# The attention bias as an identity matmul, the residual as one VectorE operation from PSUM, y loaded ahead of text, and new slots in the plans

### What is the reference?

```python
h = tok_ref(x, ...)                        # 32 images, 196 patches of 768, LayerNorm, @ W + bias, LayerNorm
h = concatenate([h, txt], axis=1)          # 196 + 77 = 273 positions of 256
h = h + attn_ref(_layernorm(h), ...)
h = h + ffn_ref(_layernorm(h), ...)        # silu(x @ wg.T) * (x @ wu.T) @ wd.T, hidden 768

# attn_ref, on every second position:
x_sub = x[:, ::2] * rsqrt(mean(x[:, ::2] ** 2) + EPS) * g_norm
x_proj, gate = split(einsum('bld,ed->ble', x_sub, w_in) + b_in, 2, axis=-1)
def step(h, xt):
    h = jnp.tanh(h * A + xt[:, :, None] * Bm)      # h: batch x 256 x 64
    y = h @ c_sum + Dv * xt
    return (h, y)
out = ys * silu(gate)
out = einsum('bld,ed->ble', out, w_out) + b_out    # b_out is the attention bias of the title
out = jnp.repeat(out, 2, axis=1)[:, :L]            # each result is added to two positions
```

### What was edited?

The attention bias is added on TensorE: one more matmul for each half of the PSUM bank multiplies a 112x112 identity by the broadcast bias rows. VectorE then adds the bank, repeated twice, to res in one operation of 112x1024; the tile attn, its semaphore, the VectorE addition of 112x512 and the GpSimd addition of 112x1024 are gone. In text passes the loads of y are issued ahead of the text loads. All tables have new slots. A smaller scratch area for DMA descriptors is asked for.

```diff
     "image": dict(
-        shrink=(0, 0, 1, 2, 3, 5, 6, 7), turn=(8, 9, 11, 11, 11, 14, 14, 15), attend=(16, 17), average=(24, 28),
-        embed=(20, 20, 22, 22, 23, 24, 25, 27, 28, 28, 29, 32), ... finish=(8, 9), raw_patch=(8, 8,
-        10, 12, 12, 14, 14, 17, 17, 17, 18, 20, 22, 22), raw_means=(23,), ...
-        attn_bias=(19,), res_stats=(22,), ... raw_shift=(34,), x_low_part=(46,), ...
-        normalise=(44, 44, 44, 51, 55, 55, 55)),
+        shrink=(0, 0, 0, 1, 2, 4, 4, 6), turn=(7, 9, 9, 10, 13, 13, 14, 14), attend=(16, 16), average=(23, 27),
+        embed=(17, 18, 20, 21, 21, 24, 25, 26, 27, 28, 28, 32), ... finish=(6, 9), raw_patch=(10, 10,
+        10, 11, 13, 14, 16, 16, 16, 16, 16, 17, 17, 17), raw_means=(18,), ...
+        res_stats=(21,), ... raw_shift=(43,), x_low_part=(46,), ...
+        normalise=(42, 44, 44, 47, 54, 54, 54), residual=(20,)),
     "text": dict(
-        shrink=(4, 4, 7, 7, 8, 8, 8, 9), attend=(13, 17), turn_fx=(31, 33), ffn_gate=(35, 38, 40, 45, 49, 51),
-        ffn_up=(35, 41, 44, 45, 49, 53), turn_xa=(17,), project=(20, 22, 34, 38), finish=(10, 12), attn_bias=(19,),
-        res_stats=(24,), res_variance=(26,), res_shift=(28,), fx_low_part=(35, 35), ln_stats=(11,), ln_shift=(15,),
-        x_low_part=(38,), ...
+        shrink=(4, 4, 5, 8, 8, 11, 13, 15), attend=(19, 21), turn_fx=(31, 32), ffn_gate=(35, 37, 40, 48, 49, 53),
+        ffn_up=(36, 41, 44, 48, 52, 53), turn_xa=(24,), project=(24, 25, 34, 43), finish=(15, 17), res_stats=(26,),
+        res_variance=(27,), res_shift=(29,), fx_low_part=(34, 35), ln_stats=(19,), ln_shift=(22,), x_low_part=(46,),
+        ... residual=(25,)),
...
 POOL_ORDER = {
     "image": (
-        ("gating", 0), ("residual", 0), ("res_rsqrt", 0), ... ("normalise", 6),
-        ("act_low_part", 4), ("act_low_part", 5)),
+        ("gating", 0), ("res_rsqrt", 0), ... ("act_low_part", 4), ("act_low_part", 5),
+        ("normalise", 6)),
...
 def sync_body
+            if post:
+                sp.wait_ge(y_wr, (q + 1) * 64)
+                ... (the two loads of yT, moved from below)
             if pre and not image:
                 ... (the four text loads)
-            if post:
-                sp.wait_ge(y_wr, (q + 1) * 64)
-                ...
 vector_body
-            def attn_bias():
+            def residual():
                 dve.wait_ge(attn_ps, q + 1)
-                if due(q):
-                    dve.wait_ge(res_done, q)
-                dve.tensor_tensor(attn[:, :, :], P[0][0:PT, :].rearrange("p (k d) -> p k d", k=2),
-                                  rows[:, 3, :].unsqueeze(1).to_broadcast([PT, 2, D]), ALU.add).then_inc(attn_done, 1)
+                dve.wait_ge(res_ld, (q + 1) * 16)
+                both = res[:, :, :].rearrange("p (a k) d -> p a (k d)", a=2)
+                dve.scalar_tensor_tensor(both, P[0][0:PT, :].unsqueeze(1).to_broadcast([PT, 2, 2 * D]), 1.0, both,
+                                         ALU.mult, ALU.add).then_inc(res_done, 1)
 gpsimd_body
-            def residual():
-                gp.wait_ge(res_ld, (q + 1) * 16)
-                gp.wait_ge(attn_done, q + 1)
-                both = res[:, :, :].rearrange("p (a k) d -> p a (k d)", a=2)
-                gp.tensor_tensor(both, both, attn[:, :, :].rearrange("p k d -> p (k d)").unsqueeze(1)
-                                 .to_broadcast([PT, 2, 2 * D]), ALU.add).then_inc(res_done, 1)
 tensor_body, average(0) and turn_fx(0)
-                        pe.wait_ge(attn_done, q + 1)
+                        pe.wait_ge(res_done, q + 1)
 attend
                     mm = pe.matmul(P[0][0:PT, k * D:k * D + D], zT[:, j, k * PT:k * PT + PT], out_w[:, j, :],
-                                   start=(j == 0), stop=(j == DB - 1))
+                                   start=(j == 0), stop=False)
+                mm = pe.matmul(P[0][0:PT, k * D:k * D + D], cst[0:PT, C_ID:C_ID + PT], rows[:, 3, :], start=False, stop=True)
 kernel
-    nc = _bacc.Bacc("TRN2", target_bir_lowering=False, num_devices=1)
+    nc = _bacc.Bacc("TRN2", target_bir_lowering=False, num_devices=1, dynamic_dma_scratch_size=8192)
```

More of the change, by code:

```diff
@@ L63 @@
     "image": dict(
-        shrink=(0, 0, 1, 2, 3, 5, 6, 7), turn=(8, 9, 11, 11, 11, 14, 14, 15), attend=(16, 17), average=(24, 28),
[L65 to L73, removed]
-    "text": dict(
-        shrink=(4, 4, 7, 7, 8, 8, 8, 9), attend=(13, 17), turn_fx=(31, 33), ffn_gate=(35, 38, 40, 45, 49, 51),
-        ffn_up=(35, 41, 44, 45, 49, 53), turn_xa=(17,), project=(20, 22, 34, 38), finish=(10, 12), attn_bias=(19,),
-        res_stats=(24,), res_variance=(26,), res_shift=(28,), fx_low_part=(35, 35), ln_stats=(11,), ln_shift=(15,),
-        x_low_part=(38,), ffn_product=(40, 44, 45, 49, 53, 55), y_copy=(2,), fx_apply=(27, 27, 28, 29),
-        fxT_copy=(31, 32), ln_apply=(14,), xaT_copy=(17,), x_copy=(24,), gate_silu=(41,), ffn_silu=(36, 38, 40, 46,
-        48, 53), act_high_part=(48, 50, 53, 54, 55, 55)),
+        shrink=(0, 0, 0, 1, 2, 4, 4, 6), turn=(7, 9, 9, 10, 13, 13, 14, 14), attend=(16, 16), average=(23, 27),
@@ new lines @@
+        embed=(17, 18, 20, 21, 21, 24, 25, 26, 27, 28, 28, 32), turn_fx=(29, 32), ffn_gate=(36, 37, 45, 46, 48, 51),
+        ffn_up=(36, 39, 45, 47, 51, 53), turn_xa=(40,), project=(43, 43, 47, 55), finish=(6, 9), raw_patch=(10, 10,
+        10, 11, 13, 14, 16, 16, 16, 16, 16, 17, 17, 17), raw_means=(18,), raw_deviation=(27,), raw_variance=(31,),
+        res_stats=(21,), res_variance=(23,), res_shift=(27,), fx_low_part=(32, 36), tok_stats=(28, 34),
+        tok_shift=(30, 41), ln_stats=(36,), ln_shift=(37,), raw_shift=(43,), x_low_part=(46,), ffn_product=(38, 43,
@@ new lines @@
+        47, 49, 53, 54), y_copy=(1,), xT_copy=(9, 9, 10, 13, 13, 14, 15, 16), fx_apply=(25, 26, 26, 28),
+        fxT_copy=(29, 31), tok_normalise=(28, 41), ln_apply=(36,), xaT_copy=(40,), x_copy=(43,), gate_silu=(55,),
+        ffn_silu=(36, 39, 44, 46, 48, 50), act_high_part=(38, 44, 47, 48, 52, 54), normalise=(42, 44, 44, 47, 54,
+        54, 54), residual=(20,)),
+    "text": dict(
+        shrink=(4, 4, 5, 8, 8, 11, 13, 15), attend=(19, 21), turn_fx=(31, 32), ffn_gate=(35, 37, 40, 48, 49, 53),
+        ffn_up=(36, 41, 44, 48, 52, 53), turn_xa=(24,), project=(24, 25, 34, 43), finish=(15, 17), res_stats=(26,),
+        res_variance=(27,), res_shift=(29,), fx_low_part=(34, 35), ln_stats=(19,), ln_shift=(22,), x_low_part=(46,),
+        ffn_product=(39, 44, 48, 51, 53, 55), y_copy=(2,), fx_apply=(28, 28, 28, 29), fxT_copy=(31, 32),
+        ln_apply=(20,), xaT_copy=(22,), x_copy=(26,), gate_silu=(51,), ffn_silu=(35, 37, 44, 47, 49, 53),
+        act_high_part=(38, 50, 52, 52, 55, 55), residual=(25,)),
@@ L81 @@
     "last": dict(
[L82 to L85, removed]
+        shrink=(3, 4, 5, 5, 7, 9, 12, 12), attend=(17, 20), turn_fx=(31, 40), ffn_gate=(41, 45, 48, 53, 53, 55),
@@ L86 @@
+        ffn_up=(42, 47, 50, 52, 54, 55), finish=(13, 14), res_stats=(23,), res_variance=(23,), res_shift=(26,),
+        fx_low_part=(31, 37), ffn_product=(41, 51, 51, 53, 55, 55), y_copy=(2,), fx_apply=(25, 26, 27, 29),
+        fxT_copy=(38, 39), ffn_silu=(40, 43, 51, 54, 55, 55), act_high_part=(52, 52, 54, 54, 55, 55), residual=(23,)),
     "first": dict(
-        turn=(5, 5, 5, 5, 5, 5, 5, 5), average=(20, 20), embed=(6, 8, 8, 9, 10, 10, 11, 11, 13, 14, 16, 16),
-        turn_xa=(21,), project=(26, 27, 33, 36), raw_patch=(0, 0, 0, 0, 0, 0, 0, 0, 0, 1, 1, 1, 2, 2),
@@ L89 @@
[L89 to L93, removed]
@@ L94 @@
-    "second": dict(
[L95 to L100, removed]
+        turn=(0, 2, 2, 2, 2, 2, 2, 2), average=(19, 23), embed=(4, 6, 6, 6, 7, 7, 7, 8, 8, 8, 9, 9), turn_xa=(32,),
@@ new lines @@
+        project=(36, 37, 39, 43), raw_patch=(1, 2, 2, 2, 2, 3, 3, 3, 3, 8, 8, 16, 16, 18), raw_means=(20,),
+        raw_deviation=(26,), raw_variance=(45,), tok_stats=(3, 16), tok_shift=(11, 45), ln_stats=(25,),
+        ln_shift=(37,), raw_shift=(48,), x_low_part=(47,), xT_copy=(0, 4, 4, 6, 6, 7, 8, 9), tok_normalise=(18, 37),
+        ln_apply=(24,), xaT_copy=(40,), x_copy=(44,), gate_silu=(50,), normalise=(46, 46, 46, 48, 48, 48, 48),
+        ffn_turn=(3, 3, 11, 17, 20, 28, 32, 38, 52, 55, 55), count_large=(55,), flag_large=(55,), ffn_even=(15, 20,
@@ new lines @@
+        24, 44, 49, 55), ffn_odd=(5, 28, 46, 49, 55)),
+    "second": dict(
+        turn=(2, 2, 2, 2, 3, 3, 3, 4), average=(28, 31), embed=(4, 13, 13, 16, 17, 18, 23, 26, 28, 33, 33, 37),
+        turn_xa=(36,), project=(37, 40, 54, 54), raw_patch=(4, 4, 6, 6, 11, 13, 20, 20, 20, 21, 21, 22, 24, 27),
+        raw_means=(29,), raw_deviation=(30,), raw_variance=(38,), tok_stats=(26, 39), tok_shift=(27, 41),
+        ln_stats=(34,), ln_shift=(35,), raw_shift=(41,), x_low_part=(47,), xT_copy=(1, 1, 1, 1, 1, 1, 2, 3),
+        tok_normalise=(26, 40), ln_apply=(34,), xaT_copy=(36,), x_copy=(44,), gate_silu=(55,), normalise=(49, 51,
+        51, 52, 52, 52, 54)),
@@ L105 @@
     "image": (
```

(39 more changed lines are left out.)

### What does the profiler show before the change?

How to read it: one execution, slowest core, us unless ns; L and a number is a source line. 1 busy time by engine, 2 the same in 40 slices (tenths; PEclk the granted TensorE clock), 3 DMA queues, 4 the chain that set the end, 5 groups by cost and what they waited for, 6 DMA issues and landing times.

```text
span 1451.3 us, 25794 instructions
## 1 busy us (share of the span) xinstructions
PE 1244.6 (86%) x7119; PEld 636.8 (44%) x7119; DVE 1076.0 (74%) x2401; ACT 1005.0 (69%) x1955; POOL 483.4 (33%) x463
## 2 busy tenths in 40 slices
PE   3777889898998989999999999998888989879855
PEld 1642445454544444445445544544344334333333
DVE  4667878787878697878687878776877878768721
ACT  1367686868776868686868786866866867758622
POOL 5213151525343434433334343432222131221231
PEclk9789999999999999999999999999999999999987
DMA  6221414132232314141404050303132231222110
GB/s 180 64 65 32 96 46 96 52 88 72 67 84 55 89 51 102 37 111 28 116 23 120 20 126 13 103 18 101 43 88 75 65 88 50 74 62 63 52 51 7
DMA packets 154925, 100.50 MB, mean 69 GB/s; under 512 B 129088, under 2 KB 143296, under 8 KB 153536
## 3 DMA queue, kind: packets, MB, share of 16 engines
q1 hardware_dynamic: 154880, 99.95, 27.3%
HBM read 58.85 MB, written 41.06 MB: 69 GB/s over the span
## 4 chain that ended last, share of the span: by engine, by line
PE 42%; ACT 21%; issue 11%; DVE 9%; DMA 8%; SPq 4%; POOL 2%; ACTq 1%; DVEq 0%; POOLq 0%
PE P L1179 9%; PE Y L1135 9%; ACT h L883 9%; PE U L1125 8%; DMA raw<-in_x 6%; DVE U L695 5%; PE P L1269 4%; PE P L1270 4%; PE P L1224 3%; ACT rawn L894 2%; PE P L1210 2%; ACT xT_act L967 2%; ACT xT_act L900 2%; ACT fsg L963 2%; ACT y_fx L950 1%
## 5 line engine op out<-in xcount | busy, mean ns | idle before, releaser
L695 DVE TENSOR_TENSOR U<-h,a_col 128x512 f32<-128x512 f32 x1096 | 726.1, 690 | 199.2 <-ACT h L883 193.0
L883 ACT ACTIVATE h<-U 128x512 f32<-128x512 f32 x1096 | 627.2, 601 | 293.1 <-PE U L1125 290.2
L1125 PE MATMUL U<-x_diag,b_st 128*128 128x512 f16 x1096 | 395.7, 392 | 120.7 <-DVE U L695 110.2
L1135 PE MATMUL Y<-h,read_st 128*32 128x512 f32 x2192 | 300.3, 621 | 0.7 <-ACT h L883 0.7
L1125 PEld LDWEIGHTS U<-x_diag,b_st 128*128 128x128 f16 x1096 | 105.8, 100 | 385.4 <-DVE U L695 290.2
L1065 POOL TENSOR_TENSOR xT_act<-act,xT_act 128x448 f16<-128x448 f32 x120 | 123.0, 1038 | 209.3 <-ACT xT_act L967 209.3
L1179 PE MATMUL P<-tok_w,xT_act 128*112 128x256 f32 x672 | 167.8, 385 | 0.9 <-ACT xT_act L900 0.9
L1179 PEld LDWEIGHTS P<-tok_w,xT_act 128*112 128x112 f32 x672 | 118.8, 179 | 40.2 <-issue 11.2
L1284 PE MATMUL P<-down_w,xT_act 128*112 128x256 bf16 x480 | 116.6, 279 | 4.9 <-POOL xT_act L1065 4.9
L1285 PE MATMUL P<-down_w,xT_act 128*112 128x256 bf16 x480 | 115.4, 277 | 0.0
L1019 POOL TENSOR_TENSOR yT<-yT,gate_fx 128x448 f32<-128x448 f32 x20 | 22.7, 1133 | 272.2 <-DMA yT<-y_scr 272.2
(11 more groups left out here) (135 smaller groups left out, 1466.6 us busy)
## 6 DMA issues: line engine op xcount, KB each, us to landing
raw<-in_x SPq DMA_DIRECT2D x42, 448.0 KB, 6.1
tok_scr<-tok SPq DMA_DIRECT2D x20, 448.0 KB, 3.3
gate_scr<-gate_o SPq DMA_DIRECT2D x20, 448.0 KB, 2.5
gate_fx<-gate_scr SPq DMA_DIRECT2D x20, 448.0 KB, 5.0
res<-tok_scr SPq DMA_DIRECT2D x20, 448.0 KB, 3.7
out<-res SPq DMA_DIRECT2D x76, 112.0 KB, 2.3
x_diag<-scan_scr SPq DMA_DIRECT2D x320, 16.0 KB
x_diag<-scan_scr SPq DMA_DIRECT2D x304, 12.0 KB
```

The source lines that it names most:

```text
L695: dve.tensor_tensor(U[bank_of(slot)][:, :].rearrange("p (l b) -> p l b", b=B), h[:, c, :].rearrange("p (l b) -> p l b", b=B), a_col[:, c * ...
L883: sc.activation(h[:, c, :], U[bank_of(slot)][:, :], ACT.Tanh, scale=1.0 / U_SCALE).then_inc(squashed, 1)
L1125: pe.matmul(U[bank_of(slot)][:, :], b_st[:, c, :], x_diag[:, c, :, t * B:t * B + B], start=False, stop=True, skip_group_check=True).then_i ...
L1135: mm = pe.matmul(Y[c4 * 32:c4 * 32 + 32, :], read_st[:, t, half, :], h[:, half * RG + c4, :], start=(j == 0), stop=(t == steps - 1), skip_ ...
```

### How fast was the old version?

| | us |
|---|---|
| time, median of 3 | 1458.93 (1458.82 to 1461.56) |
| the profiled execution's own time | 1453.06 |
| its span in the profile | 1451.3 |
| PE busy | 1244.6 (86%) |
| DVE busy | 1076.0 (74%) |
| ACT busy | 1005.0 (69%) |
| POOL busy | 483.4 (33%) |
| granted TensorE clock, mean | 0.957 |

### Did it help?

Change in run time: -2.7%.

| | before | after |
|---|---|---|
| time, median | 1460.24 us (1458.82 to 1468.16, 4 runs) | 1422.85 us (1416.98 to 1424.49, 4 runs) |
| ratio | | 0.9726, 95% interval 0.968 to 0.977 |
| span of the profiled execution | 1451.3 us | 1422.6 us |
| granted clock, mean of the span | 0.957 | 0.963 |

The change is faster by 37 us by the medians, and by 28.7 us in the two profiled executions. The first line is from the page of the kernel after, then come its groups for the scan, the new matmuls and the new operation, each with busy us, mean ns and the idle time before.

A forecast was written before the change was run, and what follows sets the result against it. The prediction took the slot sequence through TensorE, VectorE and ScalarE as the bound. Waits for text (-21) and raw pixels (-10), arithmetic (+13) and res (+6) gave -12 us, about 1446, set at 1445 us, range 1424 to 1466.

The forecast's parts named there:

- The arithmetic is a cost: Every pass: 0.5 to 0.7 us more on VectorE, at most 1.16 us on TensorE; 13 us charged over 20 passes.
- the removal from GpSimd: Residual addition, 2.36 us a pass, leaves GpSimd; counted almost nothing because GpSimd idled before it in every pass.
- The wait for text: Text passes: ln_stats from slot 11 to 19 outlasts the later text load, ending VectorE's 3.5 us wait; up to 21 us.
- VectorE waiting for res: Text passes: VectorE itself waits for the res load, which starts later as finish moves to slot 17; 6 us charged.
- the strongest way to a slower kernel: Text res stalls of 3 us, x_low_part delaying diagonal loads, TensorE work in full in image passes; about 1468 us, slower 0.24.
- the wait for raw pixels: Image passes: first use two slots later frees up to 20 us of VectorE's waits over 11 passes; 10 us counted.
- the halving: Image passes: half the raw-pixel gain of up to 20 us counted, as GpSimd's later last normalise delays that load.

### Why was the prediction right in direction and too small?

The prediction said faster, by a sum of -12 us that it rounded to 1445 us, with a range of 1424 to 1466. Measured were 1422.85 us beside 1460.24 us, which is -37 us and under the range. By stages the sum was about -3 us for the image passes and -9 us for the text end. The profiled executions gave -18.6 us and -15.4 us, with a start that was 5.4 us longer. The image passes are where it failed.

The main cause of the measured gain is the new tables together with the order of the loads. With them and the old arithmetic (bias added by VectorE, residual by GpSimd) the kernel took 1409.9 us beside 1452.6 us (ratio 0.970), while the new arithmetic (bias as an identity matmul, residual by VectorE) with the old tables took 1487.5 us (ratio 1.024). The first of these kernels also kept the smaller scratch area for DMA descriptors, whose share was not tried.

- **The arithmetic is a cost: right, and its size depends on the slots.** The prediction priced the VectorE operation at 1.2 to 1.35 us (1.22 us measured), the identity's matmuls at 1.16 us a pass at most (1.27 us of busy time measured) and the removal from GpSimd at nothing, and charged 13 us. In the old slots it cost 35 us: 1.25 us a pass at equal clock, and more with a clock down to 0.93. In the new slots it seems to cost 0.6 us in each image pass, 68.8 against 68.25 us, and nothing measurable in text, 56.0 against 56.2 us; over 11 image passes some 7 us, by the profiled executions alone; the ratios of the whole times, 0.975 and 0.970, overlap.
- **The wait for text: right in sum by luck, wrong in how it is won.** The prediction counted 21 us for moving the first use of the text from slot 11 to 19, less 6 us for waiting on res. The text end of the kernel fell by 15.4 us from the 12th pass on (6.2 + 7.7 + 1.5), and the wait for text from 21.0 to 3.6 us in 300 us. But the later slot by itself didn't bring it. With the later first use alone a text pass went from 58.5 to 65.8 us, since TensorE then stopped 2.8 us for zT at slot 13; with the loads of y ahead of the text loads alone to 60.9 us; with both, and the attention matmuls and all else of the text table in their old slots, to 61.5 us. Only the whole new text table gave 56 us.
- **VectorE waiting for res: wrong.** The prediction charged 6 us; 1.7 us were measured in the whole kernel. With it falls the strongest way to a slower kernel, of which it was a part; nor did the scan wait for its diagonal loads anywhere from 1000 to 1300 us.
- **The image passes are the step that failed.** The prediction counted 10 us for the wait for raw pixels, half of what that wait was, less the arithmetic's share, about -3 us net. It put at nothing what the idle stretches of TensorE do to its clock. Measured were -18.6 us. The new tables with the old arithmetic brought a pass from 70.6 to 68.25 us, 2.3 us or 26 us over 11 passes, of which the arithmetic then took 7.

  Two idle stretches of TensorE a pass stood behind the loss. One was the stop for raw pixels, 1.3 to 1.7 us. The other came where VectorE's addition of EPS to two values took 1.16 us instead of 0.17 us beside GpSimd's addition to tok: TensorE idled 2.11 and 0.83 us there. After 6 of 10 of the first kind and 6 of 9 of the second the clock fell to 0.50. A pass of the kernel before without a fall took 68.8 us, with one 69.8 to 70.4, with two 71.4 to 71.6 us. In nine passes it had twelve falls, the changed kernel one, and without a fall the changed kernel's passes took 68.6 to 68.9 us. So at an equal clock the whole change gave an image pass next to nothing (one pass of the kernel before stands for that clock), and nearly all of its gain there came with the falls, eleven fewer in nine passes at 1 to 1.5 us each. What the stop for raw pixels had cost at any clock was spent again on the new arithmetic, 0.6 us, and on something in the other new slots that no run names.

  Two runs tell the two stretches apart, as far as that goes. With the first use of raw pixels two slots later, and nothing else changed in image passes, a pass took 69.3 us, 1.3 us less where the prediction had 0.9 us, so the halving was too much. With the token work also moved, so that the addition of EPS took 0.17 us, a pass took 67.2 us in the mean, 66.5 us at a clock of 1.00. Most likely the rest of the loss, 1 us a pass, thus goes back to that operation.

So the sum had read the waits by releaser and missed two things that aren't waits in the rows: an operation that is long, not late, and the clock. The Trainium skill, SBUF — State Buffer, in the section on SBUF's two separate sides, says that VectorE and GpSimd share one pair of ports under an exclusive lock, taken by VectorE operations in a two-port mode or, against a GpSimd operation that reads SBUF, with two SBUF inputs. The trace agrees: the TENSOR_SCALAR took 1.16 us beside GpSimd and ended within 0.1 us of GpSimd's addition, the form with two SBUF inputs 1.22 us, and 0.17 us without a neighbour. The Trainium skill, TensorE: Matmul & The Clock Gate, in the section on what's actually happening, has 1.2 GHz as the level of an idle engine and 2.4 GHz as the other. The trace agrees with its two levels, 0.50 and 1.00 of full speed.

What stays open: how much of the clock's part any one edit owns. The same idle stretch is followed by a fall of the clock in one pass and not in the next: 12 of 19 times in the kernel before, 19 of 19 in the kernel with the loads of y ahead of the text loads, which has in substance the same image passes, yet took 71.6 us for each where the kernel before took 70.6 us in the mean. Differences of a microsecond a pass that come with the clock can thus belong to the execution. Those at equal clock are firmer, though few passes stand behind some: at 1.00 68.8 us before (one pass), 70.1 us with the new arithmetic alone (one pass), 67.9 to 69.1 us with the new tables and the old arithmetic (nine passes, median 68.1 us). The edit that took the overlap away moved four table entries beside that of the raw pixels, and an order, and which of them carries the 2.1 us was not tried. Nor was it tried which further slot of the text table is needed, nor what the smaller scratch area does.

### What carries over to other kernels?

In a kernel whose engines pass work to each other slot by slot, a wait that goes away uncovers the next one: removing a stop of 3.5 us for the text load let TensorE run into a stop of 2.8 us for zT at a lower clock, and the pass grew by 7 us. Price a set of moves as a set, by the next load or result that each engine will meet. Before the sum, cut the trace into passes and set their lengths beside the granted clock; and compare the shortest and the longest run of each small operation, since a stall behind GpSimd stands in the busy column and in no list of waits.

### What did the runs show of the hardware?

- An operation on two values a partition took 0.17 us alone and 1.16 to 1.22 us beside GpSimd's addition of 112x512, as TENSOR_SCALAR and as SCALAR_TENSOR_TENSOR alike. In the changed kernel the same seems to befall another operation: the low part of x (128x448, VectorE) took 1.80 us in the median, against 0.77 us before and 0.62 us at its shortest, and in the pass looked at (618.77 to 620.57 us) GpSimd's addition of 128x448 ran inside it from 619.06 to 620.09 us.
- In a stream that kept TensorE busy for some 90% of a pass, idle stretches of 1.2 to 2.1 us were followed by a granted clock of 0.50, though not each time: 12 of 19 in the kernel before, 19 of 19 with the loads of y ahead of the text loads, 9 of 9 with the first use of raw pixels and text later. Stretches of 1.15 us were followed by one in 0 of 9 cases in the changed kernel, in 0 of 10 when it was run again and in 0 of 10 with the new tables and the old arithmetic, but in 4 of 10 in the kernel with the token work moved, where a second stretch of 0.81 us came right behind. One fall cost a pass 1 to 1.7 us (68.8 to 69.8 or 70.4 us before, 66.5 to 68.2 us with the token work moved), and the time of the kernel before went with the clock from one execution to the next, from 1448.0 us at a mean of 0.957 to 1464.7 us at 0.941.
